# A gated recurrence over 512 steps: the matmul of 256 columns a step whose sums nobody reads is left out

### What is the reference?

```python
# x: (8, 512, 256), h0 = cond_1024: (8, 256)
# w_W: (512, 512), wx_W and wh_W: (256, 256), all fp32
def step(h, x_t):
    fused = jax.nn.sigmoid(jnp.concatenate([x_t, h], axis=-1) @ w_W + w_b)
    hidden_state, output_state = jnp.split(fused, 2, axis=-1)
    memory_state = x_t @ wx_W + wx_b + hidden_state * (h @ wh_W + wh_b)
    h_new = output_state * h + (1.0 - output_state) * jnp.tanh(memory_state)
    return (h_new, h_new)
_, hs = jax.lax.scan(step, h0, xT)
return x + jnp.swapaxes(hs, 0, 1)
```

### Which lines change?

The helper `stay_busy` and its one call, the last thing that TensorE does in each step, are left out. The matmul took the reset gate's first 128 columns of weights and 256 columns of the same weight tile as moving data. It waited for nothing and signalled nothing. Nothing else is touched.

```diff
-            def stay_busy(par):
-
-                unread = bank_z[par][:, 1::2]
-                nc.tensor.matmul(unread, weights(ws, 0, 0, R, 0), ws[:, 0, 0, 0:unread.shape[1]], start=False, stop=True,
-                                 skip_group_check=True)
-
@@
                     else:
                         k, rest = sg - FIRST, GROUP - FIRST
                         issue_all(then[k * len(then) // rest:(k + 1) * len(then) // rest])
-                    stay_busy(1 - par)
```

### What did one profiled run look like?

The page is one execution under the profiler, slowest core; times in us unless marked ns, Lnnn a source line. Parts: engine busy times, 40 slices in busy tenths (PEclk is TensorE's granted clock), DMA queues, the critical chain, the costliest instruction groups (busy, mean ns, idle before and its releaser), DMA issues.

```text
span 867.0 us, 56815 instructions
## 1 busy us (share of the span) xinstructions
PE 850.1 (98%) x24290; PEld 715.2 (82%) x24290; DVE 543.4 (63%) x2716; ACT 391.5 (45%) x1677; POOL 6.2 (1%) x22
## 2 busy tenths in 40 slices
PE   6999999999999999999999999999999999999998
PEld 4888888888888888888888888888888888888887
DVE  6666666666666666666666666666666666666665
ACT  3444444444444444444444444444444444444444
POOL 2000000000000000000000000000000000000000
PEclk9999999999999999999999999999999999999999
DMA  2000000000000000000000000000000000000000
GB/s 96 4 12 12 12 12 12 0 12 12 12 12 0 12 12 12 12 12 0 12 12 12 12 0 12 12 12 12 11 1 12 12 12 12 0 12 12 12 6 6
DMA packets 10232, 10.29 MB, mean 12 GB/s; under 512 B 1264, under 2 KB 9712, under 8 KB 10224
## 3 DMA queue, kind: packets, MB, share of 16 engines
q1 hardware_dynamic: 9936, 10.10, 3.6%
q10 hardware_dynamic: 288, 0.07, 0.0%
HBM read 5.97 MB, written 4.19 MB: 12 GB/s over the span
## 4 chain that ended last, share of the span: by engine, by line
PE 83%; DVE 9%; ACT 6%; issue 2%; DMA 0%; DVEq 0%
PE bank_r L549 25%; PE bank_c L556 15%; PE banks_mz L549 13%; PE banks_mz L490 11%; PE banks_mz L453 10%; PE bank_r L490 6%; DVE highs L404 4%; DVE banks_mz L399 4%; PE bank_c L490 3%; ACT reset_row L310 3%; ACT banks_mz L315 3%; DMA h_sb<-h 0%; DVE ws L381 0%; DVE tops L341 0%; DVE wi_last L386 0%
## 5 line engine op out<-in xcount | busy, mean ns | idle before, releaser
L278 ACT ACTIVATE carry<-carry,unit 128x16 f32<-128x16 f32 x513 | 163.0, 318 | 206.5 <-DVE carry L406 199.9
L549 PEld LDWEIGHTS bank_r<-highs,ws 128*128 128x128 f16 x4096 | 135.9, 96 | 138.7 <-DVE highs L404 138.7
L556 PE MATMUL bank_c<-highs,ws 128*128 128x8 f16 x4096 | 231.2, 169 | 0.0
L399 DVE TENSOR_TENSOR_SCAN banks_mz<-reset_row,bank_c 128x32 f32<-128x32 f32 x512 | 117.1, 229 | 172.2 <-ACT reset_row L310 172.2
L404 DVE TENSOR_TENSOR_SCAN highs<-banks_mz,carry 128x48 f16<-128x48 f32 x512 | 131.2, 256 | 126.9 <-ACT banks_mz L315 126.9
L453 PE MATMUL banks_mz<-ws 128*128 128x256 f16 x512 | 199.0, 389 | 0.0
L549 PE MATMUL bank_r<-highs,ws 128*128 128x32 f16 x4096 | 188.7, 181 | 7.5
L549 PE MATMUL banks_mz<-highs,ws 128*128 128x16 f16 x4096 | 179.9, 176 | 0.0
L556 PEld LDWEIGHTS bank_c<-highs,ws 128*128 128x128 f16 x4096 | 174.3, 96 | 0.0
L315 ACT ACTIVATE banks_mz<-banks_mz 128x32 f32<-128x32 f32 x512 | 93.2, 182 | 151.0 <-DVE banks_mz L399 151.0
L310 ACT ACTIVATE reset_row<-bank_r 128x16 f32<-128x16 f32 x512 | 95.3, 186 | 105.8 <-PE bank_r L549 105.8
(11 more groups left out here) (79 smaller groups left out, 1258.0 us busy)
## 6 DMA issues: line engine op xcount, KB each, us to landing
X<-x SPq DMA_DIRECT2D x33, 128.0 KB, 2.1
y<-X SPq DMA_DIRECT2D x32, 128.0 KB, 1.7
ws<-w_state SPq DMA_DIRECT2D x2, 384.0 KB, 3.7
wi<-w_input SPq DMA_DIRECT2D x2, 384.0 KB, 5.3
bias<-bias ACTq DMA_DIRECT2D x1, 64.0 KB, 4.2
h_sb<-h ACTq DMA_DIRECT2D x1, 8.0 KB, 3.6
```

The source lines that it names most:

```text
L278: return nc.scalar.activation(turned_state(q), state(q), ACT.Identity, scale=-1.0, bias=state_unit)
L399: nc.vector.tensor_tensor_scan(memory(par, sg), reset_row[:, :], memory_sums(par, sg), 0.0, ALU.mult, ALU.add).then_inc(gate_operands, 1)
L549: last = nc.tensor.matmul(to, weights(ws, part, kc, gate, o), moving, start=False, stop=True, skip_group_check=True)
L556: last = nc.tensor.matmul(hidden_sums(par, sg, o), weights(ws, part, kc, C, o), half_columns(half, q, kc), start=False, stop=True, skip_gr ...
```

### How long did it take before?

| | |
|---|---|
| three timed runs | 868.9, 869.21 and 869.96 us |
| the profiled execution's own time | 868.88 us |
| its span in the trace | 867.0 us |
| PE (matmul) | 850.1 us busy (98%), 24290 instructions |
| PEld (weight load) | 715.2 us busy (82%), 24290 |
| DVE (VectorE) | 543.4 us busy (63%), 2716 |
| ACT (ScalarE) | 391.5 us busy (45%), 1677 |
| L453 PE MATMUL, 128x256 | 199.0 us busy, 512 of them, 389 ns mean |
| granted TensorE clock | 9 tenths or more in all 40 slices |

### What happened to the run time?

New time over old: 1.0038, so close to no change.

The kernel without the matmul takes 872.57 us (median of 5 runs, 871.57 to 872.85) against 868.9 us before (5 runs, 868.7 to 869.96). The ratio is 1.0038, with a 95% interval of 1.0027 to 1.0049: slower by 0.4%. The likeliest time of the prediction was 869.0 us. The profiled execution took 872.57 us, with a span of 870.8 us against 867.0.

A forecast was written before the change was run, and what follows sets the result against it. The prediction took the loop to be bound by a chain going round once a step (1.66 us), not by TensorE's issue. The sum on the path was 0, giving 869.0 us, with a range of 865 to 985 us.

The forecast's parts named there:

- All of it lies ahead of a wait that ends on VectorE: Each step's removed 256 columns, 55 us of TensorE issue over 512 steps, precede that wait; the path changes by 0.
- the forecast of the idle time: TensorE's idle time at the weight loads should grow from 0.27 to about 0.38 us a step, the period staying 1.66 us.
- So the likeliest time is 869.0 us: Whole kernel: period stays 1.66 us a step and nothing is gained; chance of within 0.2% was 0.47.
- The stretch without a matmul: A 2 us trace window with TensorE doing nothing and the clock granted in full, taken as showing no fall.
- The clock goes to 1.2 GHz in part of the steps: In the loop: a quarter of 512 steps 0.90 us longer, giving 984 us; slower by over 0.2% had chance 0.44.
- The 1.28: TensorE's work per step after the change, about 1.28 us, taking up to 2.56 us at the low clock.

### Why was the prediction wrong?

**The main cause.** The kernel without the matmul is 3.7 us slower (872.57 against 868.9 us) mainly because TensorE's granted clock falls from 2.4 to 1.2 GHz in 17 short stretches of the loop, where it was full throughout before. The 51 steps they touch are 2.7 us longer together, and the 460 others take 1.658 us, as before. That is the loop's part of the 3.8 us by which the profiled span grew; the other 1.2 us lie outside the loop. That it is the columns, and those of the thin steps, the first three of each eight, in which TensorE has least to issue, was shown by runs. With the matmul kept but cut to 8 columns the kernel took 872.06 us. With all 256 columns in only the three thin steps it took 869.37 us, with a full clock throughout the loop, and with as many columns in only the last three of each eight 872.82 us.

**"All of it lies ahead of a wait that ends on VectorE", so that the sum on the path is 0: right at the full clock.** The 55 us of issue taken away bought nothing, and in steps without a low moment the period stayed 1.658 us. The time turned into idle time, but the forecast of the idle time was off: ahead of the opening weight loads the mean went from 0.27 to 0.31 us (146.6 us in 477 waits), not to 0.38, while the idle time ahead of the opening matmuls rose from 7.5 to 82.5 us over the run. The idle time of the weight loads before was not all slack, as the unread matmul was still under way in it. Its own load was over at 401.44 us, its matmul went from 401.37 to 401.75 by its modelled end, and the next load came at 401.70:

```profile
401.34 0.10 PEld L453 LDWEIGHTS banks_mz<-ws 128*128 128x128 f16 x1
401.37 0.38 PE L453 MATMUL banks_mz<-ws 128*128 128x256 f16 x1
```

**"So the likeliest time is 869.0 us": the step that failed.** It rested on a clock that stays full. The argument was that the trace before had no stretch in which it fell, one of 2 us without any matmul among them. But a full clock in one load does not tell that it stays so in a thinner one. The prediction also looked at the load of the loop as a whole, while what counted was its thinnest place. Three of every eight steps have ten products for the candidate bank alone; the stretch that ends with them had TensorE busy 2.87 of 3.42 us without the matmul, against 3.30 with it, and in 17 of 64 groups the clock fell right behind them. "TensorE: Matmul & The Clock Gate" in the Trainium skill, under "HAM oscillation — how this bites in real kernels", describes a loop whose TensorE lapses to half clock again and again while it waits for DMA between bursts of work; here, too, the granted clock goes between 1.00 and 0.50 repeatedly, though the waits in it are of 0.39 us.

**The stretch without a matmul was misread.** The window from 2.00 to 4.00 us prints a granted clock of 1.00, but the clock record of the trace before begins at 10.3 us, and a view counts what lies ahead of the record as full. The matmuls tell another clock. Below are the first ones before, then the ten that fill TensorE's waiting time ahead of the loop (their sums are not read either), before and after, and what follows that fill after:

```profile
4.19 1.46 PE L506 MATMUL banks_mz<-pick,ones 128*128 128x384 bf16 x4 [4.19 <-POOL pick L239]
...
6.39 3.36 PE L506 MATMUL banks_mz<-pick,ones 128*128 128x384 bf16 x10
...
6.32 2.49 PE L500 MATMUL banks_mz<-pick,ones 128*128 128x384 bf16 x10
...
10.80 0.44 PE L484 MATMUL bank_c<-pick_units,brows 128*128 128x64 bf16 x6 [1.99 <-ACT pick_units L290]
```

Before, the matmuls of 384 columns are 0.32 us apart in both sets, from the second of each on, and the last begins at 9.23 us. 384 columns in 0.32 us are 1.2 GHz. After, where the clock record begins with the full clock at 7.8 us, the last five are 0.16 us apart (7.83 to 8.48). So right behind the idle stretch TensorE ran at 1.2 GHz, and that row gave the full clock no support.

**"The clock goes to 1.2 GHz in part of the steps": the right mechanism, with both of its sizes wrong.** It was put as the strongest way to slower, with a quarter of the steps low at 0.90 us each and 984 us. Measured were 51 of 511 steps touched, a tenth, and 0.10 us for the dearest of them. That 872.57 us lies between 865 and 985 does not confirm this price, which was about nine times too high. The 0.90 came from doubling all of TensorE's 1.28 us. The 1.28 itself took off the idle 0.27 us and the matmul's 0.11, though the two overlap; after, 1.66 - 0.31 = 1.35 us are left. The larger miss is the doubling. In a low step the eight matmuls of 32 columns that open it are issued in 0.29 us (274.98 to 275.27) in place of 0.21 (271.67 to 271.88), and the path from the first load to the reset sums grows only from 0.66 to 0.74 us. Products of 8 columns hardly slow at all: six of them begin between 275.27 and 275.43 us, 27 ns apart at the low clock. "TensorE: Matmul & The Clock Gate" in the Trainium skill says, under "Wait — 56ns, not 53.3ns?", that "Start-to-start never drops below ≈25 ns however small N is"; this trace agrees, with 27 ns for 8 columns. What does slow are the products of 64 columns behind the state products, and they had the idle time to grow into.

**What the removal itself did to the price.** The matmul that kept the clock up also would have been the dearest thing in a low step. With it left in the last five of eight steps and out of the thin three, the clock fell in 43 stretches, a fully low step took 2.19 us and the kernel 897.22 us. There the state products began 0.44 us after their operand was ready, behind the unread matmul. With it in the last three of eight only, so that the steps that run low have none, the clock fell in 19 stretches, a low step took 1.76 us and the kernel 872.82 us. So leaving it out everywhere costs the clock but also makes its loss cheap.

**Left open.** Which groups of eight get a low stretch (17 of 64 without the matmul, 43 in the run at 897 us) is not explained by these runs; thin places of the same load (2.87 us of 3.42, at 270.39 and at 283.66) had one behind them and had none. The number of stretches and the price of each both differ between the run at 897 us (43 stretches, 25 us lost in the loop, 0.58 us each) and the one at 872.82 us (19 stretches, 3.3 us, 0.17 us each), and only the price was traced to the matmul. How few columns in the thin steps would do was not tried. The 0.36 us ahead of the loop stand beside a low clock in the same instructions, from 11.2 to 14.6 us of the span. There the fill ran in part at the full clock, was over at 8.8 us and left TensorE idle for 1.99 us; before, it ran low to 9.75 us, and the idle time was 1.04 us. The change does not touch this part, and three of the four profiled runs with an edit have the full clock from 9.6 to 10.2 us on, as before, so the 0.36 us are not ascribed to the change. The 0.8 us behind the last scan are unexplained.

### What carries over to other kernels?

Idle time on TensorE says that an instruction can go without lengthening the chain, not that it can go: if it streams columns, look for the place in the loop where TensorE is least busy and ask what the clock does there. Put a fill in those thin steps first: here three eighths of it, in the thin steps, gave the whole time, and a fill left in the steps that ran low made them five times as dear. To estimate the price of a low clock, double the wide matmuls and hardly the narrow ones. What slows on the chain counts in full (0.08 us here); what slows behind it counts only beyond the idle time ahead of the next wait. And check where the clock record of a trace begins before a printed 1.00 is used as evidence; the spacing of equal matmuls tells the clock too.

### What did the runs show of the hardware that was not expected?

- A step of this kernel that is at 1.2 GHz from end to end costs 0.10 us more (1.76 against 1.66 us), and one that is low only in its last 0.96 us costs nothing (1.66 us), although the array runs at half its speed.
- The clock fell behind a place 2.87 us busy of 3.42, with no idle time in it over 0.39 us, and was back after two steps with TensorE busy throughout. Behind another place of the same load it stayed full.
- Ahead of its clock record a trace prints 1.00. In the kernel before, matmuls of 384 columns there were 0.32 us apart, which is 1.2 GHz.
- A slice row that shows 9 throughout can hide this: with eight columns in place of 256 all 40 digits are 9, while the mean clock is 0.976 and the loop has 12 low stretches.
